# Spreading the ranks and summing the chosen rows later in the batch of a routed feed-forward network

### Which function is being tuned?

```python
sel_scores, sel_idx = coor_descent_route(x, routing_token, 256)   # 256 of 512 tokens per batch
routed = x[batch_range, sel_idx]
h = gelu(rms_norm(routed) @ w1_heavy + b1_heavy)                   # 256 -> 1024
routed_out = (h @ w2_heavy + b2_heavy) * sel_scores[..., None]     # 1024 -> 256
heavy_out = zeros_like(x).at[batch_range, sel_idx].set(routed_out)
return light_out + heavy_out
```

### Which lines change?

Within each batch's body, TensorE issues the four transposes of `spread_ranks` after the last pair's `up` instead of before it. VectorE issues `chosen_rows` after the last pair's `lo_gelu`, and so also after `combine`, instead of before them. No instruction is added or removed.

```diff
                 up(b, par, 2)
                 down(b, par, 0)
+                up(b, par, 3)
                 if more2:
                     spread_ranks(nc, pe, f, b + 2, rank_rows, s, g, kept)
-                up(b, par, 3)
                 down(b, par, 1)
...
                 lo_gelu(b, 2)
-                if more2:
-                    chosen_rows(nc, v, f, b + 2, par, rank_rows, s, g, kept)
                 if hawk_ln is not None and more and not more2:
                     hawk_scales(nc, v, 0, g, hawk_ln, sh.h_ln3, sh.h_sd3)
                 if prev2:
                     combine(b - 2, par)
                 lo_gelu(b, 3)
+                if more2:
+                    chosen_rows(nc, v, f, b + 2, par, rank_rows, s, g, kept)
                 if prev2 and more:
                     moments(b - 2)
```

### What did one profiled run look like?

The page is one execution under the profiler, slowest core; times in us unless marked ns, Lnnn a source line. Parts: engine busy times, 40 slices in busy tenths (PEclk is TensorE's granted clock), DMA queues, the critical chain, the costliest instruction groups (busy, mean ns, idle before and its releaser), DMA issues. The chain is left out here.

```text
span 786.5 us, 13294 instructions
## 1 busy us (share of the span) xinstructions
PE 675.9 (86%) x4232; PEld 595.0 (76%) x4232; DVE 645.1 (82%) x1533; ACT 472.7 (60%) x877; POOL 361.6 (46%) x279
## 2 busy tenths in 40 slices
PE   3999999946879999988999999998964787998996
PEld 2788778835768999976777777786853676898996
DVE  5768888689876787778899999999898988588864
ACT  4554333217964644656878878977752796455552
POOL 4843443007923645533046534624440883364651
PEclk9999999967979999999999999999996799999999
DMA  9111000003330222211000000000000333023343
GB/s 334 82 60 61 0 0 0 1 0 108 107 95 28 68 78 83 68 44 64 1 1 1 0 2 0 0 0 1 1 0 0 109 107 102 28 68 116 125 134 128
DMA packets 27985, 43.40 MB, mean 55 GB/s; under 512 B 2256, under 2 KB 22736, under 8 KB 27296
## 3 DMA queue, kind: packets, MB, share of 16 engines
q1 hardware_dynamic: 24816, 34.64, 12.9%
q0 software_dynamic: 2976, 8.13, 3.2%
q10 hardware_dynamic: 144, 0.02, 0.0%
HBM read 26.23 MB, written 16.55 MB: 54 GB/s over the span
## 5 line engine op out<-in xcount | busy, mean ns | idle before, releaser
L1337 ACT ACTIVATE h_gh<-h_hid,g_vec 128x256 fp32r<-128x256 f32 x128 | 62.2, 486 | 66.9 <-PE h_hid L87 66.6
L1918 POOL TENSOR_TENSOR h_si<-h_si,h_xc 128x512 f32<-128x512 f32 x21 | 36.3, 1753 | 96.6 <-ACT h_si L1702 96.6
L1394 DVE TENSOR_TENSOR h_gl<-h_hid,h_gh 128x512 fp32r<-128x512 f32 x64 | 43.9, 687 | 44.5 <-ACT h_hid L1338 42.0
L979 DVE SCALAR_TENSOR_TENSOR k_ind<-l_exp,l_u,l_kth 8x512 f32<-8x512 f32 x100 | 73.9, 739 | 4.7 <-ACT l_exp L929 1.2
L87 PE MATMUL h_acc<-g_w_h,h_gh 128*128 128x256 f32 x256 | 72.8, 285 | 3.8 <-DVE h_gl L1394 3.8
L87 PE MATMUL h_hid<-h_yg_h,g_w_h 128*128 128x256 f32 x256 | 74.6, 291 | 1.0 <-DVE h_yg_l L1386 1.0
L87 PE MATMUL h_acc<-g_w_l,h_gh 128*128 128x256 f32 x256 | 72.7, 284 | 0.0
L87 PE MATMUL h_acc<-g_w_h,h_gl 128*128 128x256 f32 x256 | 72.5, 283 | 0.0
L87 PE MATMUL h_hid<-h_yg_h,g_w_l 128*128 128x256 f32 x256 | 72.1, 282 | 0.0
L87 PE MATMUL h_hid<-h_yg_l,g_w_h 128*128 128x256 f32 x256 | 72.0, 281 | 0.0
L1154 POOL DMA_INDIRECT k_y<-tokens,k_to_gather x32 | 35.1, 1096 | 71.3 <-issue 40.9
(11 more groups left out here) (352 smaller groups left out, 2305.6 us busy)
## 6 DMA issues: line engine op xcount, KB each, us to landing
tokens<-k_y SPq DMA_DIRECT2D x16, 512.0 KB, 2.8
k_keys<-tokens SPq DMA_DIRECT2D x13, 512.0 KB, 3.9
k_keys<-key_rows SPq DMA_DIRECT2D x14, 256.0 KB, 4.4
out<-g_x SPq DMA_DIRECT2D x7, 512.0 KB, 3.6
g_x<-in_x SPq DMA_DIRECT2D x2, 1536.0 KB, 12.1
raw_ff<-in_w SPq DMA_DIRECT2D x2, 1152.0 KB, 17.2
raw_ff<-in_gw SPq DMA_DIRECT2D x1, 1152.0 KB, 5.2
g_x<-in_x SPq DMA_DIRECT2D x2, 512.0 KB, 5.4
```

The lines of the kernel that those rows point to most:

```text
L979: nc.vector.scalar_tensor_tensor(junk, exps, u, w.kth[:, 0:1].broadcast_to([B, N]), ALU.min, ALU.mult, accum_out=w.u[:, (j + 1) % 2:(j + 1 ...
L1337: nc.scalar.activation(w.gh[:, p, u % 2, :], whole, ACT.Gelu, bias=g.b1[:, u:u + 1])
L1394: nc.vector.tensor_tensor(w.gl[:, p, :, :], hid[p][:, :].rearrange("p (u s) -> p u s", u=2), w.gh[:, p, :, :].bitcast(F32), ALU.subtract). ...
L1918: nc.gpsimd.tensor_tensor(w.si[:, j, :], w.si[:, j, :], w.xc[:, par, j, :], ALU.mult).then_inc(s.h_m1, 1)
```

### What were the times without the change?

| What | Value |
|---|---|
| median of 3 runs | 790.58 us (790.3 to 793.12) |
| the profiled execution, its span | 788.31 us, 786.5 us |
| TensorE busy, mean granted clock | 675.9 us (86%), 0.954 |
| VectorE busy | 645.1 us (82%) |
| ScalarE busy | 472.7 us (60%) |
| GpSimd busy | 361.6 us (46%) |

### What was predicted before the run?

TensorE sets the pace before; after the change the loop through turn, layer, gelu, indices and gather becomes the bound. Some 17 us in the second round and 7 us in the first: 790.6 plus 24, about 814 us, range 802 to 822.

### Faster or slower?

The kernel now needs 2.8% more time.

The changed kernel takes 813.69 us (median of 4 runs, 807.41 to 813.92) against 790.44 us: ratio 1.0285, 95% interval 1.024 to 1.033, so slower. Three of its runs lie at 813.6 to 813.9 us with a mean granted clock of 0.939 to 0.943, the fourth at 807.4 us with 0.951. The profiled execution took 813.92 us, span 812.2 us.

What follows compares the result with a forecast made beforehand.

Steps and rivals of the forecast that it cites:

- the gather had no slack: Second heavy round: the turn at 744.00 us started the moment its gather landed, 6.4 us after the indices at 737.62.
- the indices would come 9.6 us after the turn: VectorE, delayed batches: layer end 5.2 us after the turn, gelu lag 1.7, low part 0.7, chosen rows 2.0; before, 6.5 us.
- the gather would still take 6.4 us after the indices: From indices done to the next turn: semaphore, descriptors and transfer, 6.4 us as before, making 16.0 us turn to turn.
- the loop has one length: Turn, layer, gelu, indices and gather become the bound: 16.0 us in the second heavy round, 15.5 us in the first.
- How the two rounds share the loss: Six turns in each heavy round: some 17 us more in the second, some 7 us more in the first.
- the waits for ranks would go: TensorE, late in the first heavy round: moving the spread removes waits of 1.2 to 1.4 us per batch, perhaps 5 us.
- 24 us: Whole kernel: the predicted total loss over both heavy rounds, added to 790.6 us to give about 814 us.
- The loops of 16.0 and 15.5 us: Predicted turn-to-turn times after the change: 16.0 us in the second heavy round, 15.5 us in the first.
- The times before, 13.0 and 14.3 us: Batch times before the change that the prediction started from: 13.0 us in the second heavy round, 14.3 us in the first.
- The strongest case for the other side: Heavy rounds: most gathers land early enough to absorb 3.1 us of delay, only rank waits vanish: 786 us; faster 0.03.

### Why the total came out right, and which terms of the sum did not

The main cause of the 23 us is that VectorE summed the token numbers for the gather (the indices) later in a batch, in a loop that had less than 1 us of slack. The loop runs from turn to turn, a turn being TensorE's transposes of gathered rows, of which six in each of the two heavy rounds are delayed. TensorE waits for a gather, which waits for indices, which since the change wait for the last pair's first layer, its gelu and its low part of that same batch. On the mean of the twelve delayed batches the indices came 10.1 us after the turn, before the change 7.5 us: 31.4 us in sum. The time from indices to turn shrank by 7.8 us in sum, and 23.6 us are left. With VectorE's half of the change alone (the sum later, the spread at its old place) the kernel took 824.18 us, with TensorE's half alone (the spread later, the sum at its old place) 793.3 us, and with both moved but the sum one place earlier, in front of the last low part, 792.49 us, all beside 789.64 us for the kernel before. So the wait for the last low part is what cost.

- **That the gather had no slack: right to within 1 us.** Before, the indices of a second-round batch were ready at 737.61 us and the turn waited 0.51 us for their gather until 744.00 us; two other turns waited 2.33 and 0.45 us. The remaining nine did not wait. At the eight of them whose gather met no store the indices were ready 5.3 to 5.8 us ahead; since gathers took 4.9 to 5.7 us after the change, their slack was at most some 0.9 us, an estimate from these figures. After, each of the twelve delayed turns waited, 24.4 us together.
- **That the indices would come 9.6 us after the turn: right at full clock.** In the batch that turned at 718.55 us they were done at 728.16 us, 9.6 us later, and 9.3 to 9.9 us in all seven at full clock. In the five batches with a stretch at half the clock it took 11.1 us. The 6.5 us before the change, which the prediction read from one batch, is the smallest of twelve; they were 6.5 to 8.9 us.
- **That the gather would still take 6.4 us after the indices: wrong, this term was too large.** It took 4.9 to 5.7 us. For the first round the prediction allowed less, 5.9 us (a loop of 15.5 us less the 9.6), and that too was more than the 4.9 to 5.3 us measured there. The prediction carried over a duration that belonged to the old order. There, the store of finished rows was issued in the middle of the gather, because `combine` (which adds a batch's results to x and so releases the store) stood right behind the sum; now `combine` runs first and the store is out before the gather begins. In the second round the store was issued 1.8 to 2.0 us after the indices before, and 3.3 to 3.9 us ahead of them after. The kernel with only the spread moved kept the old order of `combine` and sum: its four batches with a store in the gather took 6.3 to 7.3 us from indices to turn, its eight batches without one 4.9 to 5.5 us.

SyncE's queue around one gather, before and then after (timeline; the store is `out<-g_x`), for the point on the gather:

```profile
736.63 0.38 SPq L1479 DMA_DIRECT2D k_keys<-tokens  x1
739.58 0.39 SPq L1484 DMA_DIRECT2D out<-g_x  x1
```

```profile
739.36 0.38 SPq L1479 DMA_DIRECT2D k_keys<-tokens  x1
741.14 0.41 SPq L1484 DMA_DIRECT2D out<-g_x  x1
```

Before, the gather of the indices ready at 737.61 us was issued from 738.66 us and let the turn begin at 744.00 us, with the store between; after, the indices came at 744.44 us, 3.3 us behind the store. No run moved the store alone, so this account rests on the traces.

- **That the loop has one length: wrong, the clock was missing.** The prediction took every matmul at full speed. Behind five of the twelve turns whose next turn is delayed, TensorE ran at a granted clock of 0.5, the lower of its two levels (1.2 GHz instead of 2.4), after it had stood idle for 2.0 to 2.5 us; twelve matmuls then took 2.56 us instead of 1.43. The loop was 14.2 to 15.1 us long at full clock and 16.3 to 16.8 us with such a stretch in it. With seven useless matmuls of 512 columns in each wait the clock stayed at 1.00 and the kernel took 803.34 us, 1.0159 times the kernel before instead of 1.0285 times. From the second to the eighth turn of the two rounds, one execution of each kernel, the clock is 6.9 of the 23.6 us and the late indices the other 16.7; the ratios put the clock at about 10 us. The Trainium skill's page "TensorE: Matmul & The Clock Gate", in the section "HAM oscillation — how this bites in real kernels", describes this kind of loop: a wait for a DMA ahead of each tile's matmuls drops the engine to its lower clock, and the price is paid tile after tile. The trace agrees, 0.61 as the mean granted clock of the 2.6 us behind the wait that ended at 750.14 us, though not behind every wait.
- **How the two rounds share the loss: wrong.** The prediction put 17 us on the second round and 7 us on the first; it was 13.2 and 10.4. It took late batches of the first round, 14.3 us each, for all six, while the mean was 80.9 / 6 = 13.5 us. In the second round it took 13.0 us from one pair of batches where the mean was 80.1 / 6 = 13.3 us, and 16.0 us for the loop against a measured mean of 93.3 / 6 = 15.5 us.
- **That the waits for ranks would go: right, and worth nothing.** Those 5 us vanished. With only the spread moved, 4.5 us of them in the first round turned into 4.2 us of waits for the gather at the turns: TensorE arrived earlier at a turn whose rows were not there sooner.

So 24 us was met by luck, by errors that cancelled. The loops of 16.0 and 15.5 us are longer than the 14.8 us a turn that both rounds took at full clock with the waits filled, some 11 us too much over the twelve turns. The times before, 13.0 and 14.3 us instead of 13.3 and 13.5, took off some 3 us on balance, and the clock that was left out another 7. The strongest case for the other side, a gather with room for the whole delay in most batches, did not hold in any of the twelve: the shortest wait was 1.5 us.

### What carries over to other kernels?

Before work is moved later on an engine that is not the bottleneck, follow what it feeds around to the same point of the next iteration: here sum, gather and turn closed a loop of 13.2 us (indices 6.9 us after the turn, the next turn 6.3 us after them) that TensorE barely covered with its own work, so a delay of 2 to 3 us had nowhere to go. A duration taken from a trace holds for the traffic beside it; when the order changes, ask which transfer will now meet it. And a wait inside a dense matmul stream can cost more than itself: look at the granted clock behind it, and try filling it before giving up on the order.

### What did the runs show of the hardware that was not expected?

Waits of much the same length ended in different clocks. In the changed kernel the clock stayed at 1.00 behind four waits of 1.5 to 1.8 us, and fell to 0.5 behind six of 2.0 to 2.5 us, at once or after up to 0.9 us of matmuls at 1.00. But behind one of 2.05 us in the first round, behind the last of the second round, 2.06 us, and behind one of 2.33 us in the kernel before, it stayed at 1.00, and with the sum in front of the last low part it fell behind one of 1.86 us. What decides it the runs do not show. The four runs of the changed kernel differ in the same way, 807.4 us at a mean clock of 0.951 against 813.6 to 813.9 us at 0.939 to 0.943.

The first rank of a batch, 0.75 us on VectorE when alone, took 3.03 us while GpSimd's join of 2.38 us ran beside it (timelines of the kernel with the sum in front of the last low part). The Trainium skill's page "SBUF — State Buffer", in the section "SBUF: two separate sides", calls the port pair that the two engines share an exclusive lock, "not a bandwidth split", which the instruction that starts first has to itself. The length agrees: 3.03 us is close to 2.38 plus 0.75. The order as recorded does not: the rank begins 0.09 us ahead of the join and is the one drawn out, and in the changed kernel a rank that begins 0.76 us ahead of its join took 3.67 us. The join took 2.35 to 2.42 us in every batch of these two kernels, with a rank beside it or without.
